# A gated four-stage block on one core: second attention by pairs of row tiles, centring ahead of the gates' tangents, row maxima ahead of the second scaling, new order of steps

**Profile.** One profiled execution on the slowest core, in us unless ns is written; L12 is line 12 of the kernel. 1 busy time (PEld: TensorE's weight loads), 2 busy tenths in 40 slices (PEclk: granted clock), 3 DMA queues, 4 the chain that ended last, 5 costly groups with the idle time before them and its releaser, 6 DMA issues.

```text
span 1257.7 us, 16350 instructions
## 1 busy us (share of the span) xinstructions
PE 1118.8 (89%) x6436; PEld 668.6 (53%) x6436; DVE 802.2 (64%) x1411; ACT 588.7 (47%) x887; POOL 165.2 (13%) x163
## 2 busy tenths in 40 slices
PE   3548989789889778999999997999999999999993
PEld 2325455445454244444444445777777777775441
DVE  4587887988988954441531214767767777773765
ACT  3845665884777653530210213555555555552210
POOL 0000010000000000000067500000000000001775
PEclk8669889899899898999999998999999999999997
DMA  8150140026004217660045524999999999994776
GB/s 324 54 182 19 34 151 17 34 80 238 18 1 149 70 40 186 195 283 1 1 168 207 212 53 157 284 286 311 306 301 317 297 272 275 285 221 160 217 225 210
DMA packets 181388, 215.03 MB, mean 171 GB/s; under 512 B 90816, under 2 KB 126272, under 8 KB 180800
## 3 DMA queue, kind: packets, MB, share of 16 engines
q1 hardware_dynamic: 171072, 180.43, 48.3%
q0 software_dynamic: 10240, 33.56, 8.3%
HBM read 125.62 MB, written 67.37 MB: 153 GB/s over the span
## 4 chain that ended last, share of the span: by engine, by line
PE 68%; DVE 13%; DMA 5%; ACT 5%; DVEq 3%; POOL 2%; issue 2%; SPq 1%; ACTq 0%; POOLq 0%
PE banks L1379 20%; PE banks L1334 13%; PE banks L1391 10%; PE banks L1359 7%; PE banks L1168 4%; DMA rows_mem<-expert_rows,small_u 3%; PE banks L1302 3%; POOL rows_mem L680 2%; PE banks L1143 2%; DVE small L1466 2%; PE banks L1190 2%; ACT arena L713 1%; PE banks L1038 1%; DVE X L1951 1%; DVE small L1430 1%
## 5 line engine op out<-in xcount | busy, mean ns | idle before, releaser
L1379 PE MATMUL banks<-rows_mem,arena 128*128 128x256 f16 (+1 forms) x2304 | 259.7, 274 | 6.5 <-DVE arena L1914 5.6
L1379 PEld LDWEIGHTS banks<-rows_mem,arena 128*128 128x128 f16 (+1 forms) x2304 | 235.7, 107 | 33.0 <-issue 7.1
L1334 PE MATMUL banks<-rowsT_mem,arena 128*128 128x512 f16 x924 | 203.9, 381 | 0.5 <-DVE arena L1770 0.5
L1334 PEld LDWEIGHTS banks<-rowsT_mem,arena 128*128 128x128 f16 x924 | 90.7, 98 | 111.2 <-issue 2.9
L680 POOL DMA_INDIRECT rows_mem<-expert_rows,small_u x64 | 71.9, 1124 | 463.1 <-DMA expert_rows<-arena 443.9
L1391 PE MATMUL banks<-arena 128*128 128x512 f16 (+1 forms) x576 | 129.7, 379 | 0.4 <-DVE arena L1934 0.4
L1359 PE MATMUL banks<-arena 128*128 128x512 f16 x528 | 114.8, 379 | 1.4 <-DVE arena L1775 1.4
L949 ACT ACTIVATE arena<-banks 128x512 f32<-128x512 f32 x44 | 26.2, 596 | 172.2 <-PE banks L1334 172.2
L1391 PEld LDWEIGHTS banks<-arena 128*128 128x128 f16 (+1 forms) x576 | 56.2, 98 | 61.9 <-issue 0.8
L1770 DVE SCALAR_TENSOR_TENSOR arena<-banks,arena 128x512 f32<-128x512 f32 x44 | 30.4, 691 | 90.8 <-ACT arena L949 89.7
L1006 ACT ACTIVATE arena<-banks 128x256 f32<-128x256 f32 (+1 forms) x96 | 36.7, 382 | 108.7 <-PE banks L1379 106.9
(11 more groups left out here) (200 smaller groups left out, 1558.4 us busy)
## 6 DMA issues: line engine op xcount, KB each, us to landing
dispatched_rows<-arena SPq DMA_DIRECT2D x4, 4096.0 KB, 15.8
expert_rows<-arena SPq DMA_DIRECT2D x32, 512.0 KB, 5.8
rows_mem<-in_L_ffn_w_gate_dram SPq DMA_DIRECT2D x16, 704.0 KB, 6.2
rows_mem<-in_L_ffn_w_up_dram SPq DMA_DIRECT2D x16, 704.0 KB, 7.6
arena<-in_L_ffn_w_gate_dram SPq DMA_DIRECT2D x16, 704.0 KB, 5.7
arena<-in_L_ffn_w_up_dram SPq DMA_DIRECT2D x16, 704.0 KB, 7.5
shared_pairs<-arena SPq DMA_DIRECT2D x3, 2816.0 KB, 23.7
rows_mem<-in_L_ffn_w_down_dram SPq DMA_DIRECT2D x16, 512.0 KB, 4.9
```

The source lines that it names most:

```text
L1334: last = pe.matmul(bank[gate_bank(b, c) + w], wt[:, wp, j, c * P:(c + 1) * P], XRT[:, b, xp, j, :], start=(n == 0 and j == 0), stop=(n == ...
L1379: last = pe.matmul(bank[2 + c][0:fn, w * CAP:(w + 1) * CAP], wt[:, wp, j, f0:f0 + fn], erT[s][:, xp, j, :], start=(n == 0 and j == 0), sto ...
```

**Starting point.**

| what | us |
|---|---|
| median of 3 runs | 1255.74 (1255.27 to 1258.39) |
| the profiled execution: its own time, its span | 1259.52, 1257.7 |
| busy: PE, DVE, ACT, POOL | 1118.8, 802.2, 588.7, 165.2 |
| PE busy in 0 to 40, 40 to 80, 80 to 120 us | 13.51, 23.86, 30.72 |
| PE busy in 440 to 480, 480 to 520 us | 29.40, 37.61 |
| PE busy in 700 to 1100 us | 393.55 |

**Computes.**

```python
def _layernorm(x, axis=-1, eps=1e-05):
    m, v = jnp.mean(x, axis, keepdims=True), jnp.var(x, axis, keepdims=True)
    return (x - m) / jnp.sqrt(v + eps)

# x [4, 512, 512], fside [4, 512, 512], ctx [4, 512, 256]
# a: SmoothQuant int8 expert per batch
def smooth_quant_linear(x, w):
    s = sqrt(max(amax_cols(|x|), EPS) / max(amax_cols(|w|), EPS))
    xs, ws = x / s, w * s
    x_scale, w_scale = rowmax(|xs|) / 127, rowmax(|ws|) / 127
    return round(xs / x_scale) @ round(ws / w_scale).T * x_scale * w_scale.T
gate, up = split(smooth_quant_linear(x_n, fside));  a = smooth_quant_linear(silu(gate) * up, ctx)
# b: Hadamard transform, int8 rows, ternary weights, relu squared, 512 -> 1024 -> 512
# c: query = ctx @ Wq.T + bq; key = ctx @ Wk.T + bk; attention = softmax(query @ key.T)
#    out = x_n @ attention
# d: RMS-normed rows, router over 32 experts, top 4, capacity 256, experts of 352,
#    a shared expert of 1408, sum of both
x = x + tanh(g_xattn[0]) * a(_layernorm(x), fside, ctx)
x = x + tanh(g_ffn[0])   * b(_layernorm(x), w_up, w_down)
x = x + tanh(g_xattn[1]) * c(_layernorm(x), ctx, Wq, bq, Wk, bk)
x = x + tanh(g_ffn[1])   * d(_layernorm(x), ...)
```

**Patch.** On ScalarE the table of tanh is loaded by an activation on a constant, and the gates' tangents come after the centring of the first batch's four tiles. On VectorE, in every batch, the row maxima of the first operand (`xnA`) are taken before the second (`fs_buf`) is scaled; a semaphore `q_scaled` guards bank 1. The second attention takes its statistics, root, centring, transposes and mixing for tiles 0 and 1, then for 2 and 3; the statistics of a pair wait for that pair of b alone. The turns of all engines are new (the strings are cut here to their last lines).

```diff
 TURNS = {
     "ACT": (
...
-        "b2 s4 b2 s1 b2 c1 b1 s1 b1 c1 s3 b2 s1 b2 r2 s1 b1 s1 b1 r1 c1 b2 c1 b4 r2 b1 c2 b2 c1 b1 c1 r7 b1 c1 b2 c1 "
-        "b1 c8 s11 r2 d1 r1 d1 r2 d1 r2 d1 r1 d2 r4"
...
+        "s1 c1 s1 c1 s2 b2 s2 b2 s1 c1 s1 b1 s1 b1 c1 b1 r1 b1 r1 b4 c1 b1 r1 b2 r1 c1 b1 r1 c2 r7 b1 c2 b2 c2 b1 c5 "
+        "s2 c1 s1 c2 s8 r2 d1 r1 d1 r2 d1 r2 d1 r1 d2 r4"
     "POOL": (
-        "a3 b1 a3 c1 b1 a1 r1 a1 r1 a1 c1 b1 a2 r2 a1 c1 b1 r2 c1 r2"
+        "a3 b1 a3 c1 b1 a1 c1 a1 r2 a1 c1 b1 a1 c1 a1 r2 a1 c1 b1 c1 r2 c2 r2"
     "SP": (
-        "a2 c2 a2 c1 a1 r1 a1 c1 r1 s16 r1 s12 r2"
+        "a2 c2 a2 c1 a2 r1 c1 r1 s16 r1 s12 r2"
...
@@ -163,6 +164,7 @@
         q_s = sem("q_s")
         q_bc = sem("q_bc")
         q_inv = sem("q_inv")
+        q_scaled = sem("q_scaled")
         q_magic = sem("q_magic")
         q_intT = sem("q_intT")
         q_lhs = sem("q_lhs")
@@ -646,9 +648,11 @@
 
             def roots_c():
                 for b in range(BATCH):
-                    pool.wait_ge(c_var, b + 1)
-                    pool.tensor_tensor(rstd["c"], veps["c"], mhalf4, ALU.pow).then_inc(c_root, 1)
-                    yield
+                    for u in range(0, TPB, 2):
+                        pool.wait_ge(c_var, 2 * b + u // 2 + 1)
+                        pool.tensor_tensor(rstd["c"][:, u:u + 2], veps["c"][:, u:u + 2], mhalf4[:, u:u + 2],
+                                           ALU.pow).then_inc(c_root, 1)
+                        yield
 
             def roots_r():
                 for b in range(BATCH):
@@ -687,11 +691,15 @@
         @block.scalar
         def _(act):
             act.wait_ge(const_in, 16)
-            act.wait_ge(gates_in, 64)
-            act.activation(tg[:, 0:1], gates[:, 0:1], ACT.Tanh)
-            act.activation(tg[:, 2:3], gates[:, 1:2], ACT.Tanh)
-            act.activation(tg[:, 1:2], gates[:, 2:3], ACT.Tanh)
-            act.activation(tg[:, 3:4], gates[:, 3:4], ACT.Tanh).then_inc(tanh_ready, 1)
+            act.activation(tg[:, 0:1], tab[:, 0:1], ACT.Tanh)
+            act.drain()
+
+            def gates_tanh():
+                act.wait_ge(gates_in, 64)
+                act.activation(tg[:, 0:1], gates[:, 0:1], ACT.Tanh)
+                act.activation(tg[:, 2:3], gates[:, 1:2], ACT.Tanh)
+                act.activation(tg[:, 1:2], gates[:, 2:3], ACT.Tanh)
+                act.activation(tg[:, 3:4], gates[:, 3:4], ACT.Tanh).then_inc(tanh_ready, 1)
 
             def ternary():
                 act.wait_ge(wb_in, 32)
@@ -733,6 +741,8 @@
                     for t in range(TPB):
                         act.activation(xnA[:, t, :], xtile(TPB * b + t), ACT.Identity, bias=nb["a"][:, t:t + 1],
                                        scale=rstd["a"][:, t:t + 1]).then_inc(a_xn, 1)
+                        if b == 0 and t == TPB - 1:
+                            gates_tanh()
                         yield
                     act.wait_ge(q_inv, 4 * b + 1)
                     magic_rows(xnA[:, 0, :], 0)
@@ -892,22 +902,19 @@
                         act.activation(probT[:, :, t * P:(t + 1) * P], bank[6 + t % 2].rearrange("p (j t) -> p j t", j=TPB),
                                        ACT.Copy).then_inc(c_pT, 1)
                         yield
-                    act.wait_ge(c_nb, b + 1)
-                    for t in range(TPB):
-                        if t >= 2:
-                            act.wait_ge(c_xnT, TPB * b + t - 1)
-                        act.activation(xnC[:, t % 2, :], xtile(TPB * b + t), ACT.Identity, bias=nb["c"][:, t:t + 1],
-                                       scale=rstd["c"][:, t:t + 1]).then_inc(c_xn, 1)
-                        yield
-                        if t >= 1:
-                            act.wait_ge(c_xnT, TPB * b + t)
-                            act.activation(xnCT[:, :, (t - 1) * P:t * P], bank[6 + (t - 1) % 2].rearrange("p (j t) -> p j t", j=DC),
+                    for u in range(0, TPB, 2):
+                        act.wait_ge(c_nb, 2 * b + u // 2 + 1)
+                        for t in (u, u + 1):
+                            if t >= 2:
+                                act.wait_ge(c_xnT, TPB * b + t - 1)
+                            act.activation(xnC[:, t % 2, :], xtile(TPB * b + t), ACT.Identity, bias=nb["c"][:, t:t + 1],
+                                           scale=rstd["c"][:, t:t + 1]).then_inc(c_xn, 1)
+                            yield
+                        for t in (u, u + 1):
+                            act.wait_ge(c_xnT, TPB * b + t + 1)
+                            act.activation(xnCT[:, :, t * P:(t + 1) * P], bank[6 + t % 2].rearrange("p (j t) -> p j t", j=DC),
                                            ACT.Copy).then_inc(c_xT, 1)
                             yield
-                    act.wait_ge(c_xnT, TPB * (b + 1))
-                    act.activation(xnCT[:, :, (TPB - 1) * P:], bank[6 + (TPB - 1) % 2].rearrange("p (j t) -> p j t", j=DC),
-                                   ACT.Copy).then_inc(c_xT, 1)
-                    yield
 
             def rows_r():
                 for b in range(BATCH):
@@ -1064,6 +1071,8 @@
                     yield
                     for t in range(2 * TPB):
                         pe.wait_ge(q_magic, 16 * b + t + 1)
+                        if t == 1:
+                            pe.wait_ge(q_scaled, b + 1)
                         if t >= 2:
                             pe.wait_ge(q_lhs, 12 * b + t - 1)
                         rows = xnA[:, t, :] if t < TPB else fs_buf[:, t - TPB, :]
@@ -1283,26 +1292,25 @@
                             last = pe.transpose(bank[6 + t % 2][:, j * P:(j + 1) * P], prob[:, t, j * P:(j + 1) * P], ident)
                         last.then_inc(c_probT, 1)
                         yield
-                    for t in range(TPB):
-                        pe.wait_ge(c_xn, TPB * b + t + 1)
-                        if t < 2:
-                            pe.wait_ge(c_pT, TPB * b + t + 3)
-                        else:
-                            pe.wait_ge(c_xT, TPB * b + t - 1)
-                        for j in range(DC):
-                            last = pe.transpose(bank[6 + t % 2][:, j * P:(j + 1) * P], xnC[:, t % 2, j * P:(j + 1) * P], ident)
-                        last.then_inc(c_xnT, 1)
-                        yield
-                    for t in range(TPB):
-                        if t < 2:
-                            pe.wait_ge(c_xT, TPB * b + t + 3)
-                        else:
-                            pe.wait_ge(c_done, TPB * b + t - 1)
-                        for j in range(DC):
-                            last = pe.matmul(bank[6 + t % 2], xnCT[:, j, t * P:(t + 1) * P], probT[:, j, :],
-                                             start=(j == 0), stop=(j == DC - 1))
-                        last.then_inc(c_mix, 1)
-                        yield
+                    for u in range(0, TPB, 2):
+                        for t in (u, u + 1):
+                            pe.wait_ge(c_xn, TPB * b + t + 1)
+                            if t < 2:
+                                pe.wait_ge(c_pT, TPB * b + t + 3)
+                            else:
+                                pe.wait_ge(c_done, TPB * b + t - 1)
+                            for j in range(DC):
+                                last = pe.transpose(bank[6 + t % 2][:, j * P:(j + 1) * P], xnC[:, t % 2, j * P:(j + 1) * P],
+                                                    ident)
+                            last.then_inc(c_xnT, 1)
+                            yield
+                        for t in (u, u + 1):
+                            pe.wait_ge(c_xT, TPB * b + t + 1)
+                            for j in range(DC):
+                                last = pe.matmul(bank[6 + t % 2], xnCT[:, j, t * P:(t + 1) * P], probT[:, j, :],
+                                                 start=(j == 0), stop=(j == DC - 1))
+                            last.then_inc(c_mix, 1)
+                            yield
 
             take_turns(TURNS["PE"], {"a": stage_a(), "b": stage_b(), "c": stage_c(), "t": ternary()})
 
@@ -1429,15 +1437,16 @@
             def stats(s, b, t):
                 dve.bn_stats(bn[s][:, 6 * t:6 * t + 6], xtile(TPB * b + t))
 
-            def moments(s, signal):
-                dve.drain()
-                for t in range(TPB):
+            def moments(s, signal, t0=0, t1=TPB):
+                dve.drain()
+                for t in range(t0, t1):
                     dve.bn_aggr(mv[s][:, 2 * t:2 * t + 2], bn[s][:, 6 * t:6 * t + 6])
                 dve.drain()
-                dve.tensor_scalar(veps[s], var_of(s), 1e-5, None, ALU.add).then_inc(signal, 1)
-
-            def shift(s):
-                return dve.scalar_tensor_tensor(nb[s], mean_of(s), -1.0, rstd[s], ALU.mult, ALU.mult)
+                dve.tensor_scalar(veps[s][:, t0:t1], var_of(s)[:, t0:t1], 1e-5, None, ALU.add).then_inc(signal, 1)
+
+            def shift(s, t0=0, t1=TPB):
```

(40 more changed lines are left out.)

**Forecast.** Latency was taken to bound the first 507 us, with TensorE waiting at the start, after row maxima and at the hand-over. 4.6 + 5.5 + 2.5 = 12.6, less about 1, gave 11.6 us: 1244 us, range 1235 to 1252.

**Effect.** The kernel now needs 0.57% less time.

The changed kernel takes 1249.53 us (median of 5 runs, 1245.95 to 1251.73) against 1255.58 us for the kernel before (median of 5): ratio 0.9943, 95% interval 0.9927 to 0.9959. By the ratio that is 0.57% or about 7.1 us faster, where 11.6 were forecast; the two medians lie 6.05 us apart. The profiled execution has a span of 1249.4 us where before it had 1257.7, a difference of 8.3.

The account below looks back on a forecast made before the run.

Parts of the forecast that it names:

- The later batches: Row maxima of the first operand ahead in batches after the first: half of 2.20 us counted each, 3 x 1.1 us.
- Late steps of the new order: Steps of the new order that wait in the wrong place: about 1 us taken off the sum.
- The hand-over: Passage to the shared weights: ScalarE converts weights to 500.3 us regardless; only rows and first gate come earlier, about 2.5 us.
- Centring ahead of the tangents: Start of the first attention: table loaded early, tangents behind centring, four centrings end near 15.4 instead of 19.98, 4.6 us off.
- Row maxima ahead of the second scaling: First attention: first operand's maxima no longer behind the second's scaling, 2.20 us per batch, all counted in the first.
- The way to the other side: In-order engines: late second-attention step ahead of the ternary block's work, 4 us a batch, eats gain, 1260 us; slower 0.04.

**Why the prediction came out as it did.**

The forecast was 1244 us, 11.6 us faster; measured were 7.1 us (ratio 0.9943, interval 0.9927 to 0.9959). Direction and range were right, the sum was too large.

**Main cause of the gain: the earlier start of the first attention, let through by the new turns of the first batch.** With the two edits of the first attention and these turns alone (old order from there on, no pairs) the kernel took 1249.68 us, ratio 0.9948. With the two edits and the old order throughout it took 1253.24 (0.9982), and with pairs and the new order but without the two edits 1257.86 (1.0013). Neither half does it alone: ScalarE's old order had six sums over the ternary weights ahead of the first magic rounding (the rounding to integers that uses the row maxima), and these can't begin before the weights land at about 26 us. The new order has four.

**Term by term.** The sum can be held against the leads over the kernel before, in the profiled executions. The first batch was counted 6.8 us (4.6 for centring, 2.2 for the row maxima), and the first attention's add came 5.7 early. The later batches were counted 3.3, and the lead grew by 5.4, to 11.1 at the last add. Late steps of the new order were counted 1 lost, and 3.7 were lost up to the end of the ternary block. The hand-over was counted 2.5 won, and 1.0 was lost. That makes 6.4 us at the first gate, where 11.6 were counted. So the hand-over (3.5 us off) and the late steps (2.7 off) were the terms most wrong, and the later batches, 2.1 better than counted, hid a part of it.

**Centring ahead of the tangents, counted 4.6 us: right.** Centring starts at 12.51 us in place of 17.07. Centring alone, with the first batch's turns, gave 0.9968 (0.9957 to 0.9980).

**Row maxima ahead of the second scaling, counted 2.2 us in the first batch: too much.** The maxima do come earlier (the first inverse scales at 27.67 in place of 35.24, 3 us more than the centring gave), but the rounding then waits in order behind the four weight sums, until 30.89: 4.56 us earlier than before, the centring's share. The chain of waits there no longer starts at the gates but at the landing of the ternary weights, which the prediction didn't look at. With the maxima left where they were and the weights landed early (24.60 us) the rounding waited 1.53 us for its scales, so what they give there hangs on the landing.

**The same in the later batches, counted half, 3 x 1.1 us: it came to nothing in the old order and to the whole sum in the new one.** With everything but the first batch's turns and the two edits old, the second, third and fourth batch's add of the first attention came 4.94, 4.97 and 4.96 us early, all from the first batch. In the third batch the rounding was 7.16 us earlier and its transposes 4.97, since TensorE's order has 7.07 us of the ternary block's up-projection ahead of them. The new order has the first transposes ahead of the up-projection. There the two edits together brought the four adds 3.20, 3.00, 6.28 and 7.10 us forward, against the kernel with pairs and the new order but without them: nothing in the second batch, 3.3 us in the third, 0.8 in the fourth. Centring was moved in the first batch only, so this is the maxima, and the third batch's rows show it (TensorE stood 2.64 us for the rounding without the edit). No run took the maxima alone out of the new order. So the sum of 3.3 was about right, but "half, since TensorE has other work" was not the reason: the step that stands next on TensorE decides, and it changed with the order. In the old order of the later batches, taking the maxima change out altogether moved the median by about 2 us with overlapping intervals, while the leads hardly moved and the first gate came earlier (498.70 against 499.85 us, with weights that landed 0.7 us earlier), so there a gain isn't shown.

**The hand-over, counted 2.5 us: it lost 1.0.** From the last add of the ternary block to the first gate it was 37.3 us before and is 38.3 after. The forecast had ScalarE held by weight conversion until the loads were in, whatever the second attention does. But the first gate stood 8.95 to 9.57 us behind the second attention's last add in all eight kernels, so it follows the attention; in the kernel after, the conversions were done by 494.5 us and the gate came at 499.32. What holds the attention is the order and the clock. Its second pair's last centring stands behind down-weight conversions, at 478.74 us. TensorE stood idle for 4.42 and 5.27 us ahead of the pair's transposes, and the mixing ran at a granted clock of 0.50 at first (1.2 GHz): 9.13 us, where the last pair before took 7.13 at 1.00. These 2.0 us end in the attention's last add; an estimate from them is that at the full clock the hand-over would have won 1.0 in place of losing it.

Put ahead of the conversions, the last steps of the attention brought the first gate forward by 4.4 us (494.88), 1.3 of it from weights that landed earlier in that execution, and the kernel still took 1248.74 us, ratio 0.9944: TensorE waited 3.5 us for the gate, its next 96 matmuls took 22.58 us in place of 20.89, the granted clock in that stretch was 0.86 in place of 1.00 (0.50 from 498 to 500 us), and the router's last products came at most 1.75 us earlier. For the clock, the Trainium skill, page "TensorE: Matmul & The Clock Gate", section "Part 1: The HAM clock gate", says that the array falls to half rate after it has been idle. The rows agree: 0.50 behind an idle stretch, both here and in the second pair's mixing.

**The way to the other side, a late step of the second attention ahead of the ternary block, was there at a small scale.** In the last batch the first attention is 11.1 us early, the ternary block's end 7.4. Before, all four tiles of the second attention were mixed by 400.5 us, 24 of the 32 matmuls ahead of the ternary block's first transposes at 396.06. After, the second pair is mixed from 401.64 to 408.67, and the block's next transposes, which stand behind it in TensorE's order, start at 408.50, 3.1 us behind the end of the rounding they need (405.38). No run undid that alone. The kernel with pairs and the new order but without the two edits loses as much there: its lead is 4.0 us at the first attention's last add, 1.0 at the end of the ternary block, and gone at the first gate. What the pairs and the later order give to the whole change beside the first batch is 2.4 us at the end of the ternary block, 0.5 at the first gate (with weights that landed 0.7 us later), and 0.0005 in the ratio, which is inside either interval.

**What to carry to other kernels.**

In a kernel whose engines follow a fixed order of steps from several streams, an earlier result is worth only what the next step in line on the consuming engine lets through; look there, in the old and in the new order, before counting a saving. The same saving, repeated in each pass, was worth nothing with the old order and 3.9 us with the new one: compare the same step's start in two traces pass by pass, where a constant lead says that only the first pass gained, and compare edit by edit within the order that will be kept. When a start is moved forward, find the next transfer that the chain meets, since that becomes the new start. And where TensorE has stood idle, look at the granted clock of what follows it before counting on a duration from another stretch.

**What the runs showed of the hardware.**

The load of ScalarE's table took 1.28 us, and put at the head of the program it ran at 0.72 us, ahead of the wait that stands before it in the source, entirely beside the first transfers. In the profile of the kernel before, the first activation followed its table load by 0.01 us (load from 15.39 to 16.67, activation at 16.68). The Trainium skill, page "ScalarE: Activation LUTs", section "What ACT_TABLE_LOAD costs", has the same load time, about 1283 ns, and adds about 1380 ns for a drain at every switch to another set. No such drain shows here: at a later switch in the kernel before, the load ran from 504.47 to 505.75 us, 0.01 behind the activation ahead of it, and the next activation started at 505.77.

The transfers of the first 26 us are not equally fast each time: in eight profiled executions with the same loads in the same order the ternary weights' landing, read as the start of the first sum behind them, varied from 24.60 to 26.60 us, and with it everything that hangs on it. Milestones of single executions that differ by less than 2 us can't be told apart without looking at that line first.

The granted clock fell to 0.50 behind idle stretches of TensorE at the hand-over, in the kernel after to 0.50 from 476 to 484 us, and 16 matmuls of 128x512 in f32 that took 7.13 us at 1.00 took 9.13 there.
